# Thirty FFN steps: root taken for two groups at once, unit rows split between VectorE and GpSimd

**Profile.** How to read it: one execution, slowest core, us unless ns; L and a number is a source line. 1 busy time by engine, 2 the same in 40 slices (tenths; PEclk the granted TensorE clock), 3 DMA queues, 4 the chain that set the end, 5 groups by cost and what they waited for, 6 DMA issues and landing times. The chain is left out here.

```text
span 1488.1 us, 28536 instructions
## 1 busy us (share of the span) xinstructions
PE 1310.0 (88%) x7975; PEld 847.7 (57%) x8035; DVE 1270.3 (85%) x2248; ACT 1117.5 (75%) x1784; POOL 791.1 (53%) x1035
## 2 busy tenths in 40 slices
PE   5599999999968999999999966899999999699596
PEld 4444444444426888888888865344444444276374
DVE  6789999999979999999999975789999999745363
ACT  5477767677738999999999945788878877474573
POOL 4134455464537999999999963123332333226154
PEclk9799999999988999999999988999999999888798
DMA  6045555555519960000000020455555555002330
GB/s 252 1 167 191 181 196 192 179 194 197 191 45 335 335 212 0 0 0 0 0 0 0 0 113 1 142 198 194 191 183 196 197 197 192 6 26 84 94 96 22
DMA packets 64680, 185.96 MB, mean 125 GB/s; under 512 B 4190, under 2 KB 46434, under 8 KB 48116
## 3 DMA queue, kind: packets, MB, share of 16 engines
q1 hardware_dynamic: 61812, 178.94, 35.4%
q0 software_dynamic: 2816, 6.37, 1.2%
HBM read 144.71 MB, written 41.09 MB: 125 GB/s over the span
## 5 line engine op out<-in xcount | busy, mean ns | idle before, releaser
L907 PE MATMUL r_p_y<-w_ffn,r_z_t 128*128 128x128 f32 x1920 | 254.1, 275 | 27.0 <-ACT r_z_t L944 23.7
L907 PEld LDWEIGHTS r_p_y<-w_ffn,r_z_t 128*128 128x128 f32 x1920 | 254.2, 193 | 6.4
L1017 POOL TENSOR_TENSOR r_stat<-r_stat,minus_half 128x4 f32<-128x4 f32 x240 | 242.4, 1010 | 18.8
L554 POOL TENSOR_TENSOR b_lo<-b_prob,b_hi 128x1024 f16<-128x1024 f32 x32 | 79.9, 2497 | 257.8 <-ACT b_hi L525 257.8
L598 DVE SCALAR_TENSOR_TENSOR b_prob<-b_adj,b_prob 128x1024 f32<-128x1024 int32 x128 | 188.0, 1472 | 25.2 <-ACT b_prob L518 25.0
L598 DVE SCALAR_TENSOR_TENSOR a_prob<-a_adj,a_prob 128x1024 f32<-128x1024 int32 x128 | 181.9, 1421 | 20.4 <-ACT a_prob L518 20.4
L518 ACT ACTIVATE b_prob<-b_p_s,shift,g_unit 128x1024 f32<-128x1024 f32 x128 | 154.1, 1204 | 53.0 <-PE b_p_s L454 52.7
L518 ACT ACTIVATE a_prob<-a_p_s 128x1024 f32<-128x1024 f32 x128 | 131.1, 1024 | 73.8 <-PE a_p_s L454 73.8
L976 DVE BATCH_NORM_STATS2 r_parts<-r_z 128x6 f32<-128x256 f32 x480 | 181.7, 420 | 1.3 <-ACT r_z L931 1.3
L554 POOL TENSOR_TENSOR a_lo<-a_prob,a_hi 128x1024 f16<-128x1024 f32 x32 | 81.5, 2547 | 181.9 <-ACT a_hi L525 181.9
L969 DVE SCALAR_TENSOR_TENSOR r_h<-r_tanh,r_p_y 128x512 f32<-128x512 f32 x240 | 164.0, 683 | 5.3 <-ACT r_tanh L927 1.6
(11 more groups left out here) (290 smaller groups left out, 3023.3 us busy)
## 6 DMA issues: line engine op xcount, KB each, us to landing
a_adj<-in_adj_t SPq DMA_DIRECT2D x64, 1024.0 KB, 4.8
b_adj<-in_adj_t SPq DMA_DIRECT2D x64, 1024.0 KB, 4.8
sorted_rows<-blank SPq DMA_DIRECT2D x7, 4160.0 KB, 32.7
e_got<-sorted_rows SPq DMA_DIRECT2D x40, 130.0 KB, 2.0
sorted_rows<-blank SPq DMA_DIRECT2D x1, 4290.0 KB, 34.4
x_rows<-in_x SPq DMA_DIRECT2D x4, 512.0 KB, 7.1
wd_raw<-in_wd SPq DMA_DIRECT2D x1, 2048.0 KB
late<-in_late SPq DMA_DIRECT2D x1, 756.0 KB
```

The source lines that it names most:

```text
L554: nc.gpsimd.tensor_tensor(lo[POOL_STEP][:], prob[POOL_STEP][:], hi[POOL_STEP][:], ALU.subtract).then_inc(s["lo_pool_ready"], 1)
L907: last = nc.tensor.matmul(out[:, D * t:D * t + D], z_t[g % R][:, P * t:P * t + P], k.w_ffn[:], start=False, stop=(t == TPC - 1), skip_grou ...
L1017: nc.gpsimd.tensor_tensor(stat[g][:, 1, :], stat[g][:, 0, :], k.minus_half[:], ALU.pow)\
```

**Old kernel.**

| | before |
|---|---|
| median of 3 runs | 1489.34 us (1489.21 to 1492.19) |
| span of the profiled execution | 1488.1 us |
| device time of that execution | not given apart from its span |
| busy in the whole span: PE, DVE, ACT, POOL | 88%, 85%, 75%, 53% |
| busy from 620 to 720 us (inside the recurrence): PE, DVE, ACT, POOL | 91.23, 98.99, 99.49, 90.96 us of 100 |
| granted TensorE clock there, of full speed | 1.00 |

**Task.**

```python
def step(h, _):
    h = h + 0.01 * jnp.tanh(h)
    h = h * jax.nn.sigmoid(h)
    h = _layernorm(h, ln_w, ln_b)      # (h - mean) * rsqrt(var + 1e-5) * w + b
    h = jnp.einsum('bsc,dc->bsd', h, W) + b
    return (h, None)
x, _ = jax.lax.scan(step, x, None, length=30)
```

**Patch.** The power and the pad now each treat the eight columns of a pair of groups; GpSimd waits for both groups' bn_stats first. VectorE does two tiles of every group, GpSimd the other two: per pair one multiplication in the form used before and three in a new form, a tensor_scalar with the root as a per-partition scalar. ScalarE does none. The two constant tiles of eight columns are set by VectorE ahead of the loop.

```diff
--- before.py
+++ after.py
@@ -845,8 +845,8 @@
     ITEMS = G * STEPS_KERNEL
     YB, TB = 4, 2
 
-    DVE_TILES, POOL_TILES = (2, 3) * (G // 2), (1,) * G
-    act_groups = [g for g in range(G) if DVE_TILES[g] + POOL_TILES[g] < TPC]
+    DVE_TILES = 2
+    PAIRS = G // 2
     UNIT_LAG, LEAVE_LAG = 4, 6
     with ExitStack() as ctx:
         def ring(name, n):
@@ -854,17 +854,23 @@
 
         R = 4
         tanh, h, z_t, z, z_unit = ring("tanh", R), ring("h", R), ring("z_t", R), ring("z", G), ring("z_unit", G)
-        parts = [k.sb(f"r_parts{g}", [P, TPC // 2, 6], F32, ctx) for g in range(G)]
-        stat = [k.sb(f"r_stat{g}", [P, 2, TPC], F32, ctx) for g in range(G)]
+        parts = [k.sb(f"r_parts{m}", [P, TPC, 6], F32, ctx) for m in range(PAIRS)]
+        stat = [k.sb(f"r_stat{m}", [P, 2, 2 * TPC], F32, ctx) for m in range(PAIRS)]
+        minus_half = k.sb("r_minus_half", [P, 2 * TPC], F32, ctx)
+        eps_sum = k.sb("r_eps_sum", [P, 2 * TPC], F32, ctx)
         p_y = [k.ps(f"r_p_y{i}", [P, TPC * D], ctx) for i in range(YB)]
         p_t = [k.ps(f"r_p_t{i}", [P, TPC * P], ctx) for i in range(TB)]
         names = ("start_ready", "y_ready", "tanh_ready", "h_ready", "z_ready", "measured", "padded", "rstd_ready",
-                 "unit_ready", "unit_act_ready", "unit_pool_ready", "t_ready", "zt_ready")
+                 "unit_ready", "unit_pool_ready", "t_ready", "zt_ready", "preset")
         s = {n: k.sem("r_" + n, ctx) for n in names}
         block = ctx.enter_context(nc.Block())
 
         def tiles(a):
             return a[:].rearrange("p (t d) -> p t d", t=TPC)
+
+        def root(g, first, last):
+
+            return stat[g // 2][:, 1, TPC * (g % 2) + first:TPC * (g % 2) + last]
 
         @block.sync
         def _(sp):
@@ -888,8 +894,6 @@
                 n = G * i + g
                 pe.wait_ge(s["unit_ready"], n + 1)
                 pe.wait_ge(s["unit_pool_ready"], n + 1)
-                if g in act_groups:
-                    pe.wait_ge(s["unit_act_ready"], len(act_groups) * i + act_groups.index(g) + 1)
                 if not (first and g < TB):
                     pe.wait_ge(s["zt_ready"], n - TB + 1)
                 for t in range(TPC):
@@ -930,20 +934,11 @@
                 act.wait_ge(s["h_ready"], n + 1)
                 nc.scalar.activation(z[g][:], h[g % R][:], ACT.Silu).then_inc(s["z_ready"], 1)
 
-            def unit(n, g):
-                if g not in act_groups:
-                    return
-                act.wait_ge(s["rstd_ready"], n + 1)
-                for t in range(DVE_TILES[g] + POOL_TILES[g], TPC):
-                    last = nc.scalar.activation(z_unit[g][:, D * t:D * t + D], z[g][:, D * t:D * t + D], ACT.Copy,
-                                                scale=stat[g][:, 1, t:t + 1])
-                last.then_inc(s["unit_act_ready"], 1)
-
             def leave(n, g):
                 act.wait_ge(s["t_ready"], n + 1)
                 nc.scalar.copy(z_t[g % R][:], p_t[g % TB][:]).then_inc(s["zt_ready"], 1)
 
-            stages = ((0, tanhs), (1, silus), (UNIT_LAG, unit), (LEAVE_LAG, leave))
+            stages = ((0, tanhs), (1, silus), (LEAVE_LAG, leave))
 
             def step(i, first):
                 for g in range(G):
@@ -973,16 +968,20 @@
 
                 dve.wait_ge(s["z_ready"], n + 1)
                 for i in range(TPC // 2):
-                    last = nc.vector.bn_stats(parts[g][:, i, :], tiles(z[g])[:, 2 * i:2 * i + 2, :].rearrange("p t d -> p d t"))
+                    last = nc.vector.bn_stats(parts[g // 2][:, TPC // 2 * (g % 2) + i, :], tiles(z[g])[:, 2 * i:2 * i + 2, :].rearrange("p t d -> p d t"))
                 last.then_inc(s["measured"], 1)
 
-            def unit(n, g):
-                dve.wait_ge(s["rstd_ready"], n + 1)
-                own = DVE_TILES[g]
-                nc.vector.tensor_tensor(tiles(z_unit[g])[:, 0:own, :], tiles(z[g])[:, 0:own, :],
-                                        stat[g][:, 1, 0:own].unsqueeze(2).broadcast_to([P, own, D]), ALU.mult).then_inc(s["unit_ready"], 1)
-
-            stages = ((0, add_tanh), (1, measure), (UNIT_LAG, unit))
+            def unit(i, m):
+
+                g = m % G
+                dve.wait_ge(s["rstd_ready"], PAIRS * i + m // 2 + 1)
+                nc.vector.tensor_tensor(tiles(z_unit[g])[:, 0:DVE_TILES, :], tiles(z[g])[:, 0:DVE_TILES, :],
+                                        root(g, 0, DVE_TILES).unsqueeze(2).broadcast_to([P, DVE_TILES, D]),
+                                        ALU.mult).then_inc(s["unit_ready"], 1)
+
+            nc.vector.memset(minus_half[:], -0.5)
+            nc.vector.memset(eps_sum[:], LN_EPS * D).then_inc(s["preset"], 1)
+            stages = ((0, add_tanh), (1, measure))
             for g in range(2):
                 start(g)
 
@@ -993,12 +992,15 @@
                     for lag, stage in stages:
                         if not (first and g < lag):
                             stage(G * i + g - lag, (g - lag) % G)
+                    if not (first and g < UNIT_LAG):
+                        unit(i, g - UNIT_LAG)
 
             peeled(dve, STEPS_KERNEL, step)
             for n in range(ITEMS, ITEMS + UNIT_LAG):
                 for lag, stage in stages:
                     if n - lag < ITEMS:
                         stage(n - lag, (n - lag) % G)
+                unit(STEPS_KERNEL, n - ITEMS - UNIT_LAG)
             for g in range(G):
                 dve.wait_ge(s["y_ready"], ITEMS + g + 1)
                 xr = k.x[:, TPC * g:TPC * g + TPC, :]
@@ -1008,26 +1010,36 @@
 
         @block.gpsimd
         def _(pool):
-            def rstds(n, g):
-
-                pool.wait_ge(s["measured"], n + 1)
-                nc.gpsimd.tensor_tensor(stat[g][:, 0, :].rearrange("p (a b) -> p a b", b=2), parts[g][:, :, 2:6:3],
-                                        k.eps_sum[:].rearrange("p (a b) -> p a b", b=2), ALU.add).then_inc(s["padded"], 1)
+            def rstds(i, m):
+
+                n = PAIRS * i + m
+                pool.wait_ge(s["measured"], 2 * n + 2)
+                nc.gpsimd.tensor_tensor(stat[m][:, 0, :].rearrange("p (a b) -> p a b", b=2), parts[m][:, :, 2:6:3],
+                                        eps_sum[:].rearrange("p (a b) -> p a b", b=2), ALU.add).then_inc(s["padded"], 1)
                 pool.wait_ge(s["padded"], n + 1)
-                nc.gpsimd.tensor_tensor(stat[g][:, 1, :], stat[g][:, 0, :], k.minus_half[:], ALU.pow)\
+                nc.gpsimd.tensor_tensor(stat[m][:, 1, :], stat[m][:, 0, :], minus_half[:], ALU.pow)\
                     .then_inc(s["rstd_ready"], 1)
 
-            def unit(n, g):
-                pool.wait_ge(s["rstd_ready"], n + 1)
-                own = slice(DVE_TILES[g], DVE_TILES[g] + POOL_TILES[g])
-                nc.gpsimd.tensor_tensor(tiles(z_unit[g])[:, own, :], tiles(z[g])[:, own, :],
-                                        stat[g][:, 1, own].unsqueeze(2).broadcast_to([P, POOL_TILES[g], D]),
-                                        ALU.mult).then_inc(s["unit_pool_ready"], 1)
+            def scaled(g, t):
+                return nc.gpsimd.tensor_scalar(z_unit[g][:, D * t:D * t + D], z[g][:, D * t:D * t + D],
+                                               root(g, t, t + 1), 1.0, ALU.mult, ALU.mult)
+
+            def unit(m):
+
+                first = slice(D * DVE_TILES, D * DVE_TILES + D)
+                nc.gpsimd.tensor_tensor(z_unit[2 * m][:, first], z[2 * m][:, first],
+                                        root(2 * m, DVE_TILES, DVE_TILES + 1).broadcast_to([P, D]), ALU.mult)
+                scaled(2 * m, DVE_TILES + 1).then_inc(s["unit_pool_ready"], 1)
+                scaled(2 * m + 1, DVE_TILES)
+                scaled(2 * m + 1, DVE_TILES + 1).then_inc(s["unit_pool_ready"], 1)
+
+            pool.wait_ge(s["preset"], 1)
 
             def step(i, first):
-                for g in range(G):
-                    rstds(G * i + g, g)
-                    unit(G * i + g, g)
+                for m in range(PAIRS):
+                    rstds(i, m)
+                    pool.wait_ge(s["rstd_ready"], PAIRS * i + m + 1)
+                    unit(m)
 
             peeled(pool, STEPS_KERNEL, step)
 
```

**Effect.** Slower: a run takes 3.2% more time than it did.

| | before | after |
|---|---|---|
| median | 1490.61 us of 4 runs (1489.21 to 1492.19) | 1533.2 us of 4 runs (1531.73 to 1551.7) |
| ratio, with its 95% interval | | 1.0315 (1.0285 to 1.0346): slower |
| device time and span of the profiled execution | span 1488.1 us | 1533.79 us, span 1532.0 us |
| one pair of groups in the recurrence | 3.45 us | 3.84 us |

The medians are 42.6 us apart, which is 2.9%. The run of 1551.7 us had a lower granted clock (0.944 against 0.955 to 0.958); it is part of the median and of the ratio, and without it the median is 1532.6 us.

A forecast was written before the change was run, and what follows sets the result against it. GpSimd's serial queue was taken as the bound; the pair falls from 3.45 to about 3.25 us, 120 x 0.2 or 24 us, plus some 2 us of backlog, less a few held back: 1467 us, range 1457 to 1503.

The forecast's parts named there:

- GpSimd bounds the recurrence before: Recurrence before the change: GpSimd's serial queue sets the pace, a gapless 1.72 us per item, 3.45 us per pair.
- If the power of eight columns costs what four cost: GpSimd's power in the recurrence: mostly fixed cost, leaned to a little; GpSimd then needs 2.80 us per pair.
- the four multiplications, priced at 1.44 us: GpSimd's multiplications per pair: all four priced at the old spacing of 0.36 us, with no row for the new form.
- The doubt: GpSimd's power: its cost might be wholly per column, 0.8 us more, so 3.6 us per pair; no row tells which.
- Allowing a little for collisions: Recurrence: GpSimd's multiplications collide a little with VectorE's, within the pair's forecast of about 3.25 us.
- The case for a slower kernel, 1507 us: Recurrence: power costs 0.2 us per column, GpSimd stays the bound at 3.6 us per pair; chance of slower 0.32.
- VectorE's floor of about 3.2 us: Recurrence: with the cheap power VectorE comes next, its own steps needing about 3.2 us per two items.
- pairing's later root taken up by the lag: Recurrence: waiting for both groups delays the root by one item, which the lag of four slots takes up.
- The 2 us expected from a shorter backlog of GpSimd's at the end of the recurrence: End of the recurrence: GpSimd's backlog should go, some 2 us less.

**Why the prediction was wrong: GpSimd stayed the bound, and it grew.**

**GpSimd bounds the recurrence before: right.** Its cycle of 1.72 us per group was gapless, and taking work from it by pairing alone, with the unit rows split as before, brought the kernel from 1490.6 to 1476.0 us and gave GpSimd a wait of 0.47 us per pair.

**The main cause of the outcome** is that GpSimd's serial work per pair of groups grew from 3.45 to 3.84 us, in 120 pairs 47 us, of which the kernel shows 42.6. With the pairing alone the kernel took 1476.0 us, with the new split alone 1630.7 us (one run, beside 1488.6 before), with both 1533.2 us: the two more tiles on GpSimd are the harm, and the pairing doesn't earn them. Per pair, from start to start in the timelines: pad 0.28, power 1.72, the four multiplications 0.38 + 1.03, together 3.41 us, about what it was before; 0.43 us more come from collisions with VectorE. It took both the dear power and the collisions to lose the 42.6 us: with the power of four columns and the collisions still there it took 1459.5 us, and with the power of eight columns and the first multiplication and the pad free of VectorE's unit rows 1499.0 us, 0.5% above the kernel before.

**"If the power of eight columns costs what four cost" was taken as the likelier case: wrong, and the first step that failed.** It took 1.65 us against 1.01. GpSimd's steps need 3.41 us alone where the sum had 2.80, and the power's 0.64 us are that difference; the four multiplications, priced at 1.44 us, took 1.41. With the power cut to four columns (the second group's roots left out) the kernel took 1459.5 us and the pair 3.20 us; the forecast, under that condition, was about 3.25 us and 1467 us, so its other terms held there within 8 us. The doubt was named, but no row priced the width, and leaning to the cheap side had nothing behind it: 0.8 of the 1.01 us lay above what a plain step of that size took.

**"Allowing a little for collisions": wrong in size, and the second step that failed.** The forecast left them some 0.05 us per pair. They took 0.24 us in the first multiplication and 0.19 us in the pad, in nearly every pair. In the changed kernel VectorE waits 0.55 us per pair for the power, so its unit rows start at the end of the power, which is also when GpSimd's own multiplication starts, and its next unit rows come 1.61 us later, just ahead of GpSimd's pad. Before, GpSimd was the bound too, but VectorE didn't wait for the root: its unit rows began 0.28 us into a power, in which the multiplication couldn't meet them. Why the engines settle in the one order or the other was not tested. When VectorE's tensor_tensor was replaced by two tensor_scalar, GpSimd's two steps went back to 0.40 and 0.20 us (the pad, since it no longer met unit rows), the pair fell to 3.51 us and the kernel to 1499.0 us. With VectorE's unit rows one slot later, GpSimd's first multiplication also took 0.40 us, but the three behind it 0.20 us more, and the kernel took 1578.0 us; VectorE's addition then waited 0.88 us per pair for the tanh behind the linear map, which is read from the timeline and was not tested apart. The trace of the kernel before had shown the price at its start and end: 0.63 us for the multiplication at 460.87 us, 0.04 us after VectorE's unit rows began, and 0.77 us for the one at 865.29 us beside unit rows of three tiles.

The Trainium skill, "SBUF — State Buffer", section "Who interferes with whom", says that a VectorE instruction with two SBUF inputs contends with a GpSimd instruction that reads SBUF, and that VectorE with at most one SBUF input, outside its two-port modes, does not. The traces agree as far as they go: the bn_stats and the addition, which reads PSUM, run beside multiplications of 0.37 us, and the two-input unit rows stretch them. The same section says that tensor_scalar can also take the shared ports; VectorE's pair of them took 0.66 us beside GpSimd's multiplication and 0.46 beside its power. It also calls the loser fully blocked. The traces agree for all but a first part of the instruction: GpSimd's multiplication, 0.40 us alone, ended 0.26 us after VectorE's unit rows did, both when these took 0.43 us and when they took 0.56. So what it does in its first 0.14 us went on beside them, and the rest waited for their end.

**The case for a slower kernel, 1507 us, was too mild.** It charged the full 0.8 us for the power's width, which is more than the 0.64 measured, but nothing for collisions, and 3.6 us per pair is below the 3.84 measured. That is why the time lies outside the range, whose top of 1503 us was even below this case: it held one of the two costs and not their sum.

**VectorE's floor of about 3.2 us, and pairing's later root taken up by the lag: right.** VectorE was gapless at 3.20 us with the short power, and pairing alone made the kernel faster. The 2 us expected from a shorter backlog of GpSimd's at the end of the recurrence did not come, 5.9 us against 6.0; with the short power it was 3.4 us. These terms would have mattered only if GpSimd had stopped being the bound.

**What to carry to other kernels.**

When the engine that bounds the kernel gets a wider instruction and more of another kind, price the width per column before leaning on a fixed cost: here a step that took five times as long as a plain one of its size was paying 0.64 of its 1.01 us for its columns. Work may be given to a bound engine only out of what it has surely saved; here pairing alone was worth 14.6 us, and the tiles moved with it cost 57. And look at what starts at the same event: two engines released by one semaphore start together each time, so a collision there comes in nearly every round, here in 114 of 120 pairs, and not now and then.

**What the runs showed of the hardware.**

GpSimd's power took 1.01 us for 128x4 and 1.65 us for 128x8 float32, that is 0.16 us per column and about 0.37 us besides, if two widths may be joined by a line; the pad took 0.20 us for either width when VectorE's unit rows didn't meet it. A 128x128 multiplication on GpSimd took 0.40 us as tensor_tensor and about 0.36 as tensor_scalar.

The unit rows of VectorE (a tensor_tensor that reads two tensors from SBUF) held GpSimd up when they ran while an instruction of GpSimd came to the end of its first 0.14 us. It then ended a fixed time after them: the multiplication 0.26 us, the pad 0.06 us (704.55 + 0.42 us against 704.64 + 0.39 in the changed kernel), the power of four columns 0.87 us (it took 1.48 us where the rows began 0.06 us behind it). Each is the time that it takes undisturbed, 0.40, 0.20 and 1.01 us, less 0.14. Unit rows that began 0.28 us into a multiplication or a power left it at 0.40 and 1.01 us. The unit rows themselves took 0.40 to 0.41 us for two tiles when undisturbed and at most 0.03 us more when they started first.
